# Key order with neighbouring slots, key clearing split between two engines, and new values ahead of the loop

## The edit

- A batch's keys lie in KT with the 11 slots next to each other for one position in the block, where they stood 8 elements apart; the distance table and the loads of V2 follow this order (eight transfers for each quarter of V2 in place of one).
- The keys of the third group of rows are cleared by ScalarE, in 16 copies scaled by the flag, and no longer by GpSimd.
- ScalarE computes six of the eight mask distances before the first squares and the rest, with the masks, before the second. Two one-element activations (idle) bring the table loads for the square root and the exponential to other places.
- New values use the bank pairs (5, 2) and (6, 7) in turn. Five of the six steps run ahead of the loop (four before); the sixth runs in the loop's first step, its addition split in two with a normalising between. Queries use the four banks of the keys and all come after the keys.
- The addition of the identity to w3T moves from the loop's second step to its fourth.

```diff
-    v["distance"] = (k // 8 * BLK + 2 * (k % 8) + c // HK)[None] - (p % T)[:, None]
+    v["distance"] = (k % NSLOT * BLK + 2 * (k // NSLOT) + c // HK)[None] - (p % T)[:, None]
...
-        QT_BANK = [5, 2]
-        T1_BANK = [3, 0, 4, 1]
-        VNEW_BANK = [(6, 7), (6, 7), (3, 0), (6, 7), (6, 7), (3, 4)]
+        QT_BANK = T1_BANK = [3, 0, 4, 1]
+        VNEW_BANK = [(5, 2), (6, 7)] * RT
...
-            at = HK * (k % 2) + k // 2
-            return KT[:, :, at:at + 8 * (NSLOT - 1) + 1:8]
+            at = HK * (k % 2) + NSLOT * (k // 2)
+            return KT[:, :, at:at + NSLOT]
...
-            for j in range(RT):
+            for j in range(RT - 1):
                 pool.wait_ge(s_k[j], 16)
                 dst, raw, flags = clear_args(kz, kraw, j)
...
+            nc.scalar.activation(idle[:, 0:1], eps[:, 0:1], ACT.Sqrt).then_inc(a_tables, 1)
...
+            def clear_last_keys(offsets):
+                j, r = RT - 1, RP[RT - 1]
+                raw = kraw[0:r, j, :].rearrange("p (g o d) -> p g o d", g=G, o=BLK)
+                for o in offsets:
+                    nc.scalar.activation(kz[0:r, j, 128 * o:128 * o + 128].rearrange("p (g d) -> p g d", g=G),
+                                         raw[:, :, o, :], ACT.Copy, scale=keep[0:r, j, o:o + 1]).then_inc(a_zk, 1)
...
+            distances(range(0, 6))
             squares(0)
...
+            distances(range(6, NT))
...
-            root(1)
-            squares(2)
+            clear_last_keys(range(0, 6))
+            squares(2)
+            clear_last_keys(range(6, BLK))
+            root(1)
             squares(3)
...
+            nc.scalar.activation(idle[:, 1:2], eps[:, 0:1], ACT.Exp).then_inc(a_tables, 1)
+            for n in range(NT):
                 queries_out(n)
...
-            for m in range(4):
-                add_new_values(m)
+            for m in range(5):
+                add_new_values(m, range(2))
...
-                if 1 <= u < B // 2 + 1:
+                if 2 <= u < B // 2 + 1:
                     normalise(2 * u - 1)
...
                 if u == 0:
-                    add_new_values(4)
-                    add_new_values(5)
-                if u == 1:
+                    add_new_values(5, range(0, 1))
+                    normalise(1)
+                    add_new_values(5, range(1, 2))
+                if u == 3:
                     add_diagonal()
...
             for u in range(B // 2 + 4):
                 if u < B // 2:
                     scores(2 * u)
+                    if u == 0:
+                        pe.wait_ge(v_vadd, 10)
                     scores(2 * u + 1)
                 if u == 0:
-                    pe.wait_ge(v_vadd, 8)
-                    new_values(4)
                     new_values(5)
```

More of the change, by code:

```diff
@@ L156, in build @@
         edge = sb("edge", [128, 1])
+        idle = sb("idle", [128, 2])
         strip = sb("strip", [128, 34])
@@ L274, in build @@
         g_zk = sem("g_zk")
+        a_zk = sem("a_zk")
+        a_tables = sem("a_tables")
         g_zv = sem("g_zv")
@@ L389, in values_in @@
             def values_in(q):
-                sp.dma_start(V2[q][0:HK, :, :],
-                             v_home[8 * NSLOT * q:8 * NSLOT * (q + 1), :]
-                             .rearrange("(b s) (o n) -> (s o) b n", s=NSLOT, n=256)).then_inc(s_v2[q], 16)
+                for o in range(8):
+                    sp.dma_start(V2[q][NSLOT * o:NSLOT * o + NSLOT, :, :],
+                                 v_home[8 * NSLOT * q:8 * NSLOT * (q + 1), 256 * o:256 * o + 256]
+                                 .rearrange("(b s) n -> s b n", s=NSLOT)).then_inc(s_v2[q], 16)
             rows_out(0)
@@ L476, in _ @@
                     pool.tensor_tensor(dst[:, g, :, :], raw[:, g, :, :], flags[:, g, :, :], ALU.mult).then_inc(g_zk, 1)
-            pool.wait_ge(g_zk, G * RT)
+            pool.wait_ge(g_zk, G * (RT - 1))
             for j in range(RT):
+                if j == RT - 1:
+                    pool.wait_ge(a_zk, BLK)
                 pool.wait_ge(s_v[j], 16)
@@ L534, in _ @@
             nc.scalar.activation(trig[:, :, :, :], red[:, :, :, :], ACT.Sin).then_inc(a_trig, 1)
+            act.wait_ge(g_ones, 3)
+            nc.scalar.activation(idle[:, 0:1], eps[:, 0:1], ACT.Sqrt).then_inc(a_tables, 1)
             for n in range(NT):
@@ L539, in queries_out @@
                 act.wait_ge(p_qt, n + 1)
-                src = bank[QT_BANK[n % 2]][:, 0:256].rearrange("p (h b t) -> p b h t", h=2, b=BT)
+                src = bank[QT_BANK[n % 4]][:, 0:256].rearrange("p (h b t) -> p b h t", h=2, b=BT)
                 dst = QT[:, BT * n:BT * n + BT, :].rearrange("p b (h t) -> p b h t", h=2)
@@ L553, in root, with distances @@
                 nc.scalar.activation(ss[:, 1, m, :], ss[:, 0, m, :], ACT.Sqrt, bias=eps[:, 0:1]).then_inc(a_root, 1)
-            act.wait_ge(g_ones, 3)
+            def distances(tiles):
+                for n in tiles:
+                    nc.scalar.activation(tile_masks[:, n, :], B_("distance"), ACT.Square, bias=mid[:, 3, n:n + 1])\
+                        .then_inc(a_dist, 1)
+            def clear_last_keys(offsets):
[4 more added lines that the diff above has]
+                                         raw[:, :, o, :], ACT.Copy, scale=keep[0:r, j, o:o + 1]).then_inc(a_zk, 1)
             act.wait_ge(p_hit, 1)
             nc.scalar.activation(kept[:, :], bank[HIT_BANK][:, 0:NR], ACT.Relu, bias=1.0, scale=-1.0).then_inc(a_kept, 1)
+            act.wait_ge(g_mid, 1)
+            distances(range(0, 6))
             squares(0)
@@ L575, in _ @@
                     .then_inc(a_mask, 1)
+            squares(1)
+            root(0)
+            act.wait_ge(a_keep, RT)
+            act.wait_ge(s_k[RT - 1], 16)
+            clear_last_keys(range(0, 6))
+            squares(2)
+            clear_last_keys(range(6, BLK))
             root(1)
-            squares(2)
             squares(3)
@@ L593, in _ @@
             root(3)
[L594 to L604, removed]
+            for k in range(2, BLK // 2):
+                keys_out(k)
+            nc.scalar.activation(idle[:, 1:2], eps[:, 0:1], ACT.Exp).then_inc(a_tables, 1)
+            for n in range(NT):
                 queries_out(n)
@@ L800, in _, with add_new_values @@
                                 .broadcast_to([128, 2, G, HD]), ALU.mult).then_inc(v_rope, 1)
-            def add_new_values(m):
+            def add_new_values(m, parities):
                 j, h = m // 2, m % 2
@@ L806, in add_new_values @@
                 kept_rows = kraw[0:RP[j], j, :].rearrange("p (q c n) -> p q c n", c=2, n=128)
-                for c in range(2):
+                for c in parities:
                     rows = kept_rows[:, 4 * h:4 * h + 4, c, :]
@@ L955, in queries @@
                 pe.wait_ge(v_rope, 2 * (n // 2) + 1)
-                if n >= 2:
-                    pe.wait_ge(a_qt, n - 1)
+                if n >= 4:
+                    pe.wait_ge(a_qt, n - 3)
                 else:
-                    pe.wait_ge(v_rope, 6)
+                    pe.wait_ge(a_t1, BLK - 2 if n < 2 else BLK)
                 for h in range(2):
-                    last = X(bank[QT_BANK[n % 2]][:, 128 * h:128 * h + 128],
+                    last = X(bank[QT_BANK[n % 4]][:, 128 * h:128 * h + 128],
                              qr[:, n, 128 * h:128 * h + 128], ident)
@@ L1028, in _ @@
             pe.wait_ge(a_zv, 2)
-            pe.wait_ge(g_zk, G * RT)
+            pe.wait_ge(g_zk, G * (RT - 1))
+            pe.wait_ge(a_zk, BLK)
             keys(0)
@@ L1034, in _ @@
             keys(3)
-            queries(0)
-            queries(1)
+            pe.wait_ge(v_rope, 6)
+            new_values(0)
             keys(4)
@@ L1039, in _ @@
             pe.wait_ge(v_rope, NT)
-            new_values(0)
+            new_values(1)
             keys(6)
-            queries(2)
-            queries(3)
             pe.wait_ge(v_vadd, 2)
-            new_values(1)
+            new_values(2)
             keys(7)
[L1047 to L1050, removed]
             pe.wait_ge(v_vadd, 4)
             new_values(3)
-            queries(6)
-            queries(7)
+            for n in range(4):
+                queries(n)
+            pe.wait_ge(v_vadd, 6)
+            new_values(4)
+            for n in range(4, NT):
+                queries(n)
             def scores(b):
@@ L1083, in weigh @@
                 if b % 8 == 0:
-                    pe.wait_ge(s_v2[b // 8], 16)
+                    pe.wait_ge(s_v2[b // 8], 16 * 8)
                 if b % BT == 0 and b >= BT:
@@ L1122, in _ @@
             pe.wait_ge(a_qt, NT)
-            pe.wait_ge(v_vadd, 6)
             for u in range(B // 2 + 4):
```

## What the kernel has to compute

```python
q, k = _rope(_rms(q, q_norm_scale), pos), _rope(_rms(k, k_norm_scale), pos)
slot, off = pos // BLOCK, pos % BLOCK                      # BLOCK = 16
blk = jnp.take_along_axis(block_tables, slot, axis=1)
k_blocks = k_blocks.at[blk, :, off, :].set(k)              # new keys and values
v_blocks = v_blocks.at[blk, :, off, :].set(v)
k_all, v_all = k_blocks[block_tables], v_blocks[block_tables]
scores = einsum('bghtd,bgsd->bghts', qg, k_all) * SCALE
allowed = (kpos <= pos) & (kpos > pos - 128)
p = softmax(where(allowed, scores, -inf))
o = einsum('bghts,bgsd->bghtd', p, v_all)
return einsum('bto,do->btd', o, Wo)
```

## Baseline

| | before |
|---|---|
| median of 3 runs | 157.63 us (157.1 to 157.84) |
| profiled execution, its own time | 156.69 us |
| its span | 154.8 us |
| mean granted TensorE clock | 0.956 |
| TensorE busy | 123.0 us (79%) |
| VectorE busy | 83.7 us (54%) |
| ScalarE busy | 89.3 us (58%) |
| GpSimd busy | 71.4 us (46%) |

### Profiler output for the unedited kernel

How to read it: one execution, slowest core, us unless ns; L and a number is a source line. 1 busy time by engine, 2 the same in 40 slices (tenths; PEclk the granted TensorE clock), 3 DMA queues, 4 the chain that set the end, 5 groups by cost and what they waited for, 6 DMA issues and landing times.

```text
span 154.8 us, 4303 instructions
## 1 busy us (share of the span) xinstructions
PE 123.0 (79%) x1686; PEld 92.6 (60%) x1686; DVE 83.7 (54%) x334; ACT 89.3 (58%) x247; POOL 71.4 (46%) x125
## 2 busy tenths in 40 slices
PE   0019744898899996989984687999999999997973
PEld 0019621465589984557763466777777767776751
DVE  0797059239808959993398512454545554543121
ACT  0304401586825993995674858668687777777200
POOL 2387778307008999994002524444444444446000
PEclk9999999999999999999999555799999999999999
DMA  2496299999330016560367974475001010000000
GB/s 76 89 325 208 38 269 269 328 245 275 117 105 2 0 33 136 114 160 1 95 203 226 249 173 181 127 163 124 9 31 35 7 36 4 34 4 34 4 34 34
DMA packets 13187, 17.81 MB, mean 115 GB/s; under 512 B 5616, under 2 KB 11600, under 8 KB 12112
## 3 DMA queue, kind: packets, MB, share of 16 engines
q1 hardware_dynamic: 11854, 11.42, 27.1%
q0 software_dynamic: 1056, 5.90, 13.7%
q10 hardware_dynamic: 258, 0.23, 0.5%
HBM read 12.17 MB, written 3.93 MB: 104 GB/s over the span
## 4 chain that ended last, share of the span: by engine, by line
PE 49%; DVE 20%; ACT 11%; another core or an unknown queue 6%; issue 5%; POOL 4%; DMA 2%; SPq 0%; DVEq 0%; ACTq 0%
PE bank L1077 7%; PE bank L1060 6%; PE bank L1089 6%; PE bank L1117 5%; PE bank L888 5%; POOL kz L488 4%; PE bank L1109 3%; DVE kraw L809 3%; PE bank L1102 3%; DVE kz L850 2%; PE bank L968 2%; PE bank L1023 2%; DMA ca<-in_const_a 2%; PE bank L1119 2%
## 5 line engine op out<-in xcount | busy, mean ns | idle before, releaser
L488 POOL TENSOR_SCALAR kz<-kz,rinv 128x176 f32<-128x176 f32 x64 | 25.7, 414 | 45.3 <-DVE rinv L825 45.2
L626 ACT ACTIVATE kz<-kz,nmax 128x176 f32<-128x176 f32 x64 | 27.5, 430 | 15.4 <-DVE nmax L850 15.3
L850 DVE CUSTOM_DVE_ANT_0 kz<-bank,masks 128x176 f32<-128x176 f32 x64 | 18.9, 334 | 14.3 <-PE bank L1060 14.3
L611 ACT ACTIVATE scratch<-bank 88x1024 f32<-88x1024 f32 x16 | 16.1, 1008 | 3.2 <-PE bank L1077 3.2
L1077 PE MATMUL bank<-cb,kz 64*88 64x64 f32 x256 | 11.7, 238 | 6.1 <-POOL kz L488 6.1
L476 POOL TENSOR_TENSOR kz<-kraw,keep 112x512 f32<-112x512 f32 (+1 forms) x12 | 12.1, 1047 | 8.3 <-ACT keep L561 8.3
L888 PE MATMUL bank<-xs,wg 32*32 32x256 f32 x128 | 10.9, 495 | 5.9 <-DVE wg L708 3.2
L1060 PE MATMUL bank<-KT,scratch 32*64 32x176 f32 x256 | 15.1, 356 | 0.6 <-DVE kraw L809 0.6
L1077 PEld LDWEIGHTS bank<-cb,kz 64*88 64x88 f32 x256 | 9.1, 132 | 10.7 <-POOL kz L488 10.5
L589 ACT ACTIVATE KT<-bank 128x352 f32<-128x352 f32 x16 | 11.7, 837 | 5.9 <-PE bank L1015 5.5
L482 POOL TENSOR_TENSOR kraw<-vraw,keep 112x512 f32<-112x512 f32 (+1 forms) x12 | 12.1, 1047 | 0.1
(11 more groups left out here) (154 smaller groups left out, 244.7 us busy)
## 6 DMA issues: line engine op xcount, KB each, us to landing
vraw<-v_home SPq DMA_DIRECT2D x3, 704.0 KB
v_home<-kraw SPq DMA_DIRECT2D x2, 896.0 KB, 5.0
masks<-tile_masks SPq DMA_DIRECT2D x16, 88.0 KB, 2.2
xs<-in_x SPq DMA_DIRECT2D x2, 512.0 KB, 4.6
v_home<-kraw SPq DMA_DIRECT2D x1, 1024.0 KB, 10.9
out_dram<-xs SPq DMA_DIRECT2D x8, 128.0 KB, 1.7
kz<-v_home SPq DMA_DIRECT2D x1, 704.0 KB
wqkvT<-in_wqkvT SPq DMA_DIRECT2D x1, 512.0 KB
```

The lines of the kernel that those rows point to most:

```text
L488: pool.tensor_scalar(P[:, b % NP, g, :], P[:, b % NP, g, :], rinv[:, b, g:g + 1], 1.0, ALU.mult, ALU.mult).then_inc(g_norm, 1)
L611: nc.scalar.activation(PT[0:HK, u % 2, :, :], wide[0:HK, :, :], ACT.Copy).then_inc(a_pt, 1)
L626: nc.scalar.activation(P[:, b % NP, g, :], P[:, b % NP, g, :], ACT.Exp, bias=nmax[:, b, g:g + 1], scale=-1.0, accum_out=rsum[:, b, g:g + 1 ...
L850: V.tensor_tensor_reduce(P[:, b % NP, g, :], bank[S_BANK[(2 * b + g) % 4]][:, 0:NKEY], masks[:, b, :], 1.0, BIG, ALU.add, ALU.min, nmax[:, ...
```

## Expected

The prediction took TensorE to bound the stretch ahead of the loop and most of the loop; 157.6 - 2.2 (first transposing) - 2.4 (clock) gave 153.0 us. It predicted 153.2 us, range 151.0 to 156.2.

## On the chip

The kernel now needs 2.2% less time.

The changed kernel took 154.2 us (median of 10 runs, 152.31 to 156.59) beside 157.07 us for the kernel before (10 runs, 156.63 to 157.84). These medians lie 2.9 us apart, or 1.8%. The ratio is 0.978, with 0.974 to 0.983 as 95% interval, so the gain is clear of the noise, but whether it is more or less than 2% is not. Ratios with an interval leave out executions more than 1.5% above the fastest of the same kernel, and medians count them all. The profiled execution took 153.93 us, its span was 152.1 us (154.8 before), its mean granted clock 0.953.

What follows compares the result with a forecast made beforehand.

Steps and rivals of the forecast that it cites:

- this mechanism: Between first scores and first transposing of probabilities: two additions of new values left, normalising between them; 85.9 to about 83.7 us, 2.2 us gained.
- TensorE sets the pace there: Ahead of the loop: TensorE is nearly always busy, so only its start and its amount of work count.
- clearing by two engines gives 1 us: Key transposes ahead of the loop: GpSimd loses four clears of 1.05 us; the transposes start about 1 us earlier.
- the moved step of new values eats it: Ahead of the loop: one step of new values, 1.1 us, moves there and uses up the earlier start.
- the first scores move by 0.3 us at most: End of the stretch ahead of the loop: the first scores should move by no more than 0.3 us.
- the exponential's table load hidden: ScalarE ahead of the loop: the exponential's table load is hidden, but TensorE sets the pace there; no separate size given.
- the shorter evictions: ScalarE ahead of the loop: key evictions of 0.84 us get shorter with neighbouring slots, but TensorE sets the pace there.
- the clock probably stay up behind the shorter gap: Loop's first three steps: with a shorter TensorE gap the clock probably stays up; 13.4 us becomes 11 us, 2.4 us gained.
- The low clock: Loop's first steps: the clock falls all the same, and the kernel takes some 155.5 us; no separate chance given.
- The price itself: Loop's first three steps: 13.4 us at the low clock against about 11 us at full clock, a difference of 2.4 us.
- The way to a slower kernel: Sixteen ScalarE clears delay squares, VectorE's rotations and TensorE by about 3 us, clock still falls: 158.6 us; chance of slower 0.07.

## Review

### Why the prediction was right, and where its steps were not

The main cause of the gain is the loop's first step. Before, VectorE did four additions of new values between the second and the third batch's maxima, and the first transposing of probabilities waited for them and for the normalising behind them. The change leaves two additions there and puts the normalising between them. With this part alone undone the changed kernel went from 154.2 to 156.5 us, almost back to the 156.8 us that the kernel before took in the same set. That is 2.3 us of a gain of 2.9 us, and the trace shows the first transposing at 85.3 us in place of 83.3 us. With only the normalising put back behind the third maximum it came 0.9 us later, so about half is the place of the normalising and the rest the two additions less. The prediction had named this mechanism and sized it at 2.2 us; between the first scores and the first transposing the trace has 2.1 us.

**Ahead of the loop: missed.** The prediction said that TensorE sets the pace there, that clearing by two engines gives 1 us, that the moved step of new values eats it, and that the first scores move by 0.3 us at most. Counted from the first projection they moved by 1.1 us. The 1 us of the earlier start was right: with all keys cleared by GpSimd again it was lost, and the kernel took 156.0 us (by the ratios to the kernel before, 1.3 us more than the changed kernel). But the moved step cost nothing. With it back in the loop the scores began at 78.8 us, as they did without (78.9 us). What ends last there in the changed kernel is ScalarE: evictions of keys, then the load of the exponential's table (1.28 us), then eight copies of queries (2.25 us). In the kernel before it was VectorE, for whose additions of new values the first scores waited 0.58 us. The prediction also called the exponential's table load hidden. It had been off the chain before (79.35 to 80.63 us, with the first exponential at 80.78 us), and the change put it on the chain, ahead of the copies that TensorE waited 0.74 us for. No run put it back behind them, so what that would gain is open. For the same reason the shorter evictions did count: with the slots apart again the scores came 0.6 us later in the trace and the kernel took 155.1 us. The Trainium skill, in "ScalarE: Activation LUTs", section "What ACT_TABLE_LOAD costs", gives 186 ns plus 0.833 ns an element for an activation with immediate scale and bias, an estimate of 479 ns for 352 elements; the trace has 478 ns for the contiguous destination, and 837 ns with elements 8 apart. The parts are not additive: with the clears put back the scores came 0.9 us later and with the slots apart 0.6 us, against the 1.1 us that all the changes together brought.

**The clock: missed.** The prediction let the clock probably stay up behind the shorter gap and counted 2.4 us for it; this is the larger miss. In the profiled execution it fell all the same: TensorE was idle for 1.64 us and for 1.75 us ahead of the first two transposings, with 1.4 us of work between, and stood at half speed from about 86.7 to 96.9 us. From the first to the fourth transposing it took 13.0 us, against 13.4 us before, so 0.4 us came where 2.4 us were counted. Two of the other executions had a mean clock of 0.989 and took 152.3 us; most had 0.953 to 0.967. The low clock was named as the less likely case, for which the prediction gave 155.5 us. The price itself was sized about right: with the gaps filled by matmuls whose result nothing reads the clock stayed at full speed, the same stretch took 10.1 us, 2.9 us less, and the kernel 151.3 us. That is 2.9 us below the changed kernel, or 2.3 us when each is taken against the kernel before of its own set. With the same filling in the kernel before, the stretch took 10.2 us in place of 13.4 us, though its times (153.5 us once, 158.2 to 160.0 us three times) give no verdict. "TensorE: Matmul & The Clock Gate" of the Trainium skill, in "Part 1: The HAM clock gate", says that the clock is either halved or whole according to how busy the engine has lately been; by that rule, filled gaps keep it whole, and the traces agree.

**Not foreseen: a loss at the front.** The square root's table load, put ahead of the first evictions of transposed tiles, stands on the chain there (1.28 us, and 0.20 us for its activation), and the evictions began at 37.5 us in place of 36.9 us. The first projection came 0.6 us later in the profiled execution, and 1.1 to 1.3 us later in three of the kernels derived from the changed one. Part of the larger figure is not the table load: the block numbers' eight transposes took up to 1.9 us there in place of 1.1 us, as they do at half clock (1.8 us at a granted clock of 0.50 in the changed kernel). But most of the 0.6 us isn't the clock: in the changed kernel with all keys cleared by GpSimd the eight transposes took 1.11 us, as before, and the evictions still began at 37.4 us. ScalarE had been idle for 1.04 us ahead of them in the kernel before, and the load with its activation takes 1.48 us, so I estimate 0.4 us for the table load. No run moved the load alone.

**The total** was predicted as 153.2 us and measured as 154.2 us, and that it came so near is partly luck. From the clock came 2.0 us less than was counted and 0.6 us was lost at the front, but 1.1 us came ahead of the scores where the prediction's sum had nothing, and the kernel before took 157.1 us over ten runs where the sum started from 157.6 us. For what did happen, a low clock, the prediction had 155.5 us. Two of its sums are off by 0.1 to 0.2 us: its terms give 153.0 us, and its slower kernel comes to 158.4 us (157.6 - 2.2 + 3) where it wrote 158.6 us.

**The way to a slower kernel** was that sixteen clears on ScalarE would delay the squares. They took 4.9 us, and the squares of the third pair ended at 53.5 us, earlier than before (56.7 us), since the mask work and the square root's table load no longer stood between the second pair's squares and these.

### What to carry to other kernels

Price an idle gap of TensorE twice: its own length, and the half clock that may follow it. Here gaps of 1.6 to 2.9 us were followed by 10 to 14 us at half speed, worth 2 to 3 us, and a few matmuls without use in the gaps took that away. When work moves from a stage to the one ahead of it, look for the engine whose chain ends that stage; where it is another, the moved work is free and a shorter instruction on that engine counts. A table load hidden behind one wait can stand in front of another, as the exponential's did here: look at who needs the engine next in the place where it goes.

### What the runs showed of the hardware

- Two short gaps did what one long one had done: 1.64 and 1.75 us idle with 1.4 us of work between were followed by half clock, and in the kernel before it fell about 2.4 us into a single gap of 2.88 us. With both short gaps filled it did not fall.
- A table load took 1.28 us and the next activation began 0.01 us behind it (36.10, 37.38, 37.39 us in the chain). The Trainium skill, in "ScalarE: Activation LUTs", section "What ACT_TABLE_LOAD costs", adds about 1.38 us of draining to each switch, 2.66 us in all; the trace shows no such addition here, and the measurement decides.
- The granted clock of the first 33 us should be read with care. The eight transposes of block numbers took 1.82 us in the changed kernel, at a clock of 0.50, and 1.86 us in the same kernel with its gaps filled, where the view shows 1.00 for the same stretch; at a clock of 1.00 the kernel before took 1.09 us. By their length the kernel with filled gaps was at half clock there too.
- In the kernel before with its gaps filled, TensorE stood still for 2.7 us inside a group of matmuls, and the profile shows nothing that it waited for. Its cause stays open.
